# Moving the copy of the transposed row maxima from ScalarE to VectorE, with new due times in a planned sparse-and-full attention kernel

## The chip, the cores and the metric

One NeuronCore of one Trainium2 chip runs the whole program. The metric is the device time of one execution in microseconds (us), lower is better. TensorE (PE), VectorE (DVE), ScalarE (ACT), GpSimd (POOL) and the queue of SyncE (SP), which issues the transfers, each work through their own list of instructions in order and meet through semaphores.

## The reference

The input is x of 2 x 1024 x 128. Two stages follow each other, each ending in a layer norm without weights (shortened):

```python
x = _layernorm(x + block_sparse_attention(x))     # 16 heads of 8; blocks of 64: first and last query block
                                                  # see all keys, the others first, last and three near blocks
# second stage
hn = _layernorm(x) * ln1_g + ln1_b
x2 = x + full_attention(hn) @ wo + bo             # 16 heads of 8, all 1024 keys
hn2 = _layernorm(x2) * ln2_g + ln2_b
idx = argmax(hn2 @ gate_w + gate_b)               # top 1 of 8 experts, 128 -> 512 -> 128, relu
x = _layernorm(x + x2 + expert[idx](hn2))
```

## The kernel before, in words

**Units.** Both attention layers are cut into 16 units: one of the 2 batches by a pair of heads. Layer 0 (sparse) has units 0 to 15, layer 1 (full) units 16 to 31; units 8 to 15 and 24 to 31 are of the second batch. Each unit is computed twice over. First come its MAX steps: PE multiplies queries by keys into a PSUM buffer, and DVE takes the largest score of each query row (L935, into NM). Then the maxima are subtracted inside a second product of keys by queries: GpSimd splits NM into three bf16 parts (kind MS, L691 to L697, into MS), PE transposes them (kind MT, L1171 to L1175), ACT copies the transposed 48 x 128 tile from PSUM to MT (L783 to L787), and SP issues two small transfers of MT into the three extra rows of QKT (L541 to L546). The EXP steps (PE L1213, ACT L782) then yield the probabilities PR, and the AV steps (PE L1166) multiply them with V into PO. After every second unit ACT copies PO to OS (kind OE), PE transposes it, and DVE normalises (kind OT, L947 and L949).

**Sizes.** In layer 0 a unit has 10 MAX steps (the first two of 1024 columns, six of 2 x 320, two of 256) and 14 EXP tiles in 10 steps. In layer 1 it has 16 MAX steps of 1024 columns and 32 EXP tiles in 16 steps. PE interleaves a MAX step with the EXP step of an earlier unit that follows it in the list (`scores`): this pair is called a beat here. It waits for all that the MAX product needs at its first instruction, so the EXP product of the beat waits with it.

**The order.** `plan` gives every step a due time in planned us and sorts; each engine then walks the same list and does its own part of each step. Due times set only the order on each engine; they are not a timer. Ties go by the second number. Within one engine nothing overtakes. A MAX step of layer 0 is 0.9 planned us after the last, one of layer 1 is 1.2. The lines that matter here:

```python
early = 11.5 if v % UNITS else 3.0
acts += [(max(max_at[v] - early, START - 1.0 + 0.1 * v), 7, "LOAD", li, u, 0)]
acts += [(max_at[v + 1] + 0.6, 2, "MS", li, u, 0), (max_at[v + 1] + 2.2, 2, "MT", li, u, 0)]
```

**PSUM rings.** What DVE reads from PSUM goes through RB, a ring of two buffers of 1024 columns; what ACT reads goes through EX, a ring of three of 512. A step takes the next buffer in the order of the list. Before PE writes the buffer of item n of the RB ring (`claim`), it waits until DVE has read item n - 2; on the EX ring, until ACT has read item n - 3. `ring_tables` puts each kind on a ring by BY_DVE and BY_ACT (L277, L278).

**The loads.** LOAD (SP, L514 to L535) issues two transfers that bring a unit's queries and keys from QS to QKT. At the first unit of a layer and batch (units 0, 8, 16, 24) it first waits for the semaphore that GpSimd raises when the projections of that batch are split into bf16 parts (kinds P1 to P4, L629 to L645, four pieces). It also waits for the EXP steps of the unit four before, since QKT has four places. Kind V (L673 to L683) is GpSimd's copy of V for a unit v; it waits until the AV steps of unit v - 2 are done.

**Between the layers.** While the second batch of layer 0 runs, the first batch of layer 1 is made ready: RES adds, SUM (DVE, L884, L887) gives mean and variance, ROOT (GpSimd, L476 to L479, twelve small steps), SCALE (GpSimd, L662, 128 rows at a time), XT (PE transposes, L1103), PJQ and PJV (PE projections, L1116 and L1120), P1 to P4. NORM_STEPS and QKV_STEPS list these with offsets; `between` turns an offset t into t0 + pace x t. The second batch of layer 1 is made ready during layer 1's first batch in the same way.

**After attention** come the routing, the expert loop and the last norm. The change touches nothing there.

Of the kernel before, what the change touches and what calls it, by code (L numbers as in the profile page):

```python
# [14 lines left out]
BF16 = mybir.dt.bfloat16  # L15

P = 128
# [3 lines left out]
TT = SEQ // P  # L21
# [3 lines left out]
PAIRS = H // 2  # L25
# [188 lines left out]
def between(steps, li, b, t0, pace=1.0):  # L214

    return [(t0 + pace * t, 9, kind, li, b, k) for kind, k, t in steps]


def plan(layers):


    beats, max_at = [], []
    t = START
    for v in range(2 * UNITS):
        n = 2 * len(layers[v // UNITS].max_acts)
        max_at.append(t)
        beats += [t + i * UNIT_LEN[v // UNITS] / n for i in range(n)]
        t += UNIT_LEN[v // UNITS]
    max_at.append(t)
    beats += [t + 1.1 * i for i in range(60)]  # L230
    acts, exp_at, exp_end, i = [], [], [], 0
    for v in range(2 * UNITS):
        li, u = divmod(v, UNITS)
        L = layers[li]
        n = 2 * len(L.max_acts)
        acts += [(max_at[v] + j * UNIT_LEN[li] / n, 3, "MAX", li, u, divmod(j, 2)) for j in range(n)]
        early = 11.5 if v % UNITS else 3.0
        acts += [(max(max_at[v] - early, START - 1.0 + 0.1 * v), 7, "LOAD", li, u, 0)]
        acts += [(max_at[v + 1] + 0.6, 2, "MS", li, u, 0), (max_at[v + 1] + 2.2, 2, "MT", li, u, 0)]
        first = min(j for j, at in enumerate(beats) if at >= max_at[v + 1] + LEAD - 0.5)  # L240
        i = max(i, first + first % 2)
        exp_at.append(beats[i])
        ready = {}
        for j, steps in enumerate(L.exp_acts):
            for h in (1, 0):
                acts.append((beats[i], 4, "EXP", li, u, (j, h)))


                i += 3 if v == UNITS - 1 and h and j in (1, 3) else 1
            for e in steps:  # L250
                for late in range(3):
                    ready[e, late] = beats[i + 1 + late] + 0.4
        acts += [(ready[gr["last"], gr.get("late", 1)], 5, "AV", li, u, g) for g, gr in enumerate(L.av_groups)]
        exp_end.append(ready[L.av_groups[-1]["last"], L.av_groups[-1].get("late", 1)] + 0.2)
        if u % 2:
            acts += [(exp_end[v] + 0.5, 6, "OE", li, u // 2, 0), (exp_end[v] + 2.2, 6, "OT", li, u // 2, 0)]
    for v in range(2 * UNITS):
        li, u = divmod(v, UNITS)
        acts += [(exp_end[v - 2] + 0.1 if v > 1 else 12.5 + 0.1 * v, 8, "V", li, u, 0)]
    acts += between(FIRST_STEPS, 0, 0, 0)  # L260
    acts += between(QKV_STEPS, 0, 1, START + 6, 1.3)
    acts += [(START + 30, 9, "FOLD", 1, 0, 0)]
    acts += between(NORM_STEPS, 1, 0, exp_end[PAIRS - 1] + 2.5)
    acts += between(QKV_STEPS, 1, 0, exp_end[PAIRS - 1] + 13.5, 0.95)
    acts += between(NORM_LATE, 1, 0, exp_end[PAIRS - 1] + 42, 1.5)
    acts += between(NORM_STEPS, 1, 1, exp_end[UNITS - 1] + 10, 2.6)
    acts += between(QKV_STEPS, 1, 1, exp_end[UNITS - 1] + 46, 2.4)
    acts += between(NORM_LATE, 1, 1, exp_end[UNITS - 1] + 130, 2)
    acts += between(POST_STEPS, 2, 0, exp_end[UNITS + PAIRS - 1] + 4, 1.5)
    acts += between(POST_STEPS, 2, 1, exp_end[2 * UNITS - 1] + 100, 1)  # L270
    acts.sort(key=lambda a: a[:2])
    return [a[2:] for a in acts]
# [1 line left out]

BY_DVE = ("MAX", "OT", "PJV", "WO", "GATE", "FOLD")  # L277
BY_ACT = ("MT", "XT", "CT", "NT", "PJQ")  # L278


def ring_tables(acts, layers):
# [14 lines left out]
def build(nc, x, Wq, bq, Wk, bk, Wv, bv, ln1_g, ln1_b, ln2_g, ln2_b, fwq, fbq, fwk, fbk, fwv, fbv, fwo, fbo,  # L296
# [4 lines left out]
    with ExitStack() as ctx:  # L301
# [149 lines left out]
        def bank(key):  # L451

            return RB[DRING[key] % NR] if key in DRING else EX[ARING[key] % NE]
# [275 lines left out]
        def _(act):  # L729
# [6 lines left out]
            def do(kind, li, u, k):  # L736
                v = UNITS * li + u
                if kind == "EXP" and not scaled[0]:
                    act.wait_ge(s_small, 16 * 12)
                    act.wait_ge(s_b, 16 * 4)  # L740
                    nc.scalar.mul(BQK[:, 1, 0:1], BQK[:, 1, 0:1], SCALE).then_inc(s_bscaled, 1)
                    nc.scalar.mul(WF[:, 0:HS], WF[:, 0:HS], SCALE).then_inc(s_wready, 1)
                    scaled[0] = True
                if kind in ("XT", "CT", "NT"):
                    ps = bank((kind, li, u, k))
                    wait_filled(act, (kind, li, u, k))
                    q = 2 * u + k
                    nc.scalar.copy(XT[:, q * 512:(q + 1) * 512], ps[:]).then_inc(s_aread, 1)  # L748
                if kind == "PJQ":
                    ps = bank((kind, li, u, k))[:, 0:512]  # L750
                    wait_filled(act, (kind, li, u, k))
                    w, half = k
                    i = piece(li, u, k)
                    bias = BQK[:, li, w:w + 1]
                    if (li, u, i) == (0, 0, 0):
                        act.wait_ge(s_b0, 16 * 2)
                        nc.scalar.mul(BQK[:, 0, 0:1], BQK[:, 0, 0:1], SCALE).then_inc(s_bscaled, 1)
                        act.wait_ge(s_bscaled, 1)
                    if (li, u) == (0, 0):
                        nc.scalar.activation(part(u, w, (Q_HI, K_HI)[w][0], half), ps, ACT.Identity,  # L760
                                             bias=bias).then_inc(s_hi, 1)
                    else:
                        n = 4 * (2 * li + u - 1) + i
                        if n >= 4:
                            act.wait_ge(s_split4, 5 * (n - 4) + 3)
                        if li == 1 and i == 0:
                            for j in range(NQ):
                                act.wait_ge(s_load[j], 32 * ((u + 1) * PAIRS // NQ))
                        nc.scalar.activation(part(u, w, (Q_HI, K_HI)[w][0], half), ps, ACT.Identity, bias=bias)  # L769
                        nc.scalar.activation(TQ[i][:], ps, ACT.Identity, bias=bias).then_inc(s_aread, 1)  # L770
                if kind == "EXP":
                    j, h = k
                    for e in LAYERS[li].exp_acts[j]:
                        n = LAYERS[li].exp_steps[e]["n"]
                        at = before(NX, v) + e
                        if at >= RING:
                            old = at - RING
                            ov = old // NX[0] if old < UNITS * NX[0] else UNITS + (old - UNITS * NX[0]) // NX[1]
                            act.wait_ge(s_av, before(NAV, ov) + av_group_of(ov // UNITS, old - before(NX, ov)) + 1)
                        key = (kind, li, u, (e, h))  # L780
                        wait_filled(act, key)
                        nc.scalar.activation(PR[:, at % RING, h, 0:n], bank(key)[:, 0:n], ACT.Exp).then_inc(s_aread, 1)  # L782
                if kind == "MT":  # L783
                    ps = bank((kind, li, u, k))
                    wait_filled(act, (kind, li, u, k))
                    wait(act, s_mrow[v % 2], 32 * (v // 2))
                    nc.scalar.copy(MT[v % 2][:], ps[:].bitcast(BF16)[0:6 * TT, 0:P]).then_inc(s_aread, 1)  # L787
                if kind == "OE":
                    pair = UNITS // 2 * li + u
                    act.wait_ge(s_av, before(NAV, 2 * pair + 2))  # L790
                    if pair:
                        wait_filled(act, ("OT",) + divmod(pair - 1, UNITS // 2) + (0,))
                    nc.scalar.copy(OS[:], PO[:]).then_inc(s_oe, 1)
# [25 lines left out]
        def _(dve):  # L819
# [23 lines left out]
            def do(kind, li, u, k):  # L843
# [82 lines left out]
                if kind == "MAX":  # L926
                    m, h = k
                    st = LAYERS[li].max_acts[m]
                    if k == (0, 0):
# [4 lines left out]
                    wait_filled(dve, (kind, li, u, k))  # L934
                    nc.vector.tensor_reduce(NM[v % 2][:, h, tiles[0]:tiles[-1] + 1], ps, AX_X, ALU.max,  # L935
                                            negate=True).then_inc(s_dread, 1)
                if kind == "OT":
                    pair = UNITS // 2 * li + u
                    b, p = divmod(u, PAIRS // 2)
# [121 lines left out]
        def _(pe):  # L1061
# [31 lines left out]
            def do(kind, li, u, k):  # L1093
# [77 lines left out]
                if kind == "MT":  # L1171
                    pe.wait_ge(s_split, 4 * (v + 1))
                    ps = claim((kind, li, u, k))
                    pe.transpose(ps[:].bitcast(BF16)[0:6 * TT, 0:P], MS[v % 2][:].rearrange("p h s t -> p (h s t)"),
                                 IDB[:]).then_inc(s_afill, 1)  # L1175
                if kind == "OT":
                    pe.wait_ge(s_oe, UNITS // 2 * li + u + 1)
                    ps = claim((kind, li, u, k))
# [114 lines left out]
```

## Time and profile before

| | us |
|---|---|
| three runs | 738.76, 752.18, 744.11 (median 744.11) |
| the profiled execution, its own time | 738.76 |
| its span, first to last instruction | 736.6 |
| layer 0, MAX and EXP beats | about 32 to 226 |
| layer 1, MAX beats | about 227 to 564 |
| last EXP and AV steps of layer 1 | to about 590 |
| routing, experts, last norm | 590 to 736.6 |

PE is the matmul engine and PEld its weight loads, which overlap it. A row of a timeline gives start and length in us, the engine, the line, the operation, what is written and read, the shapes, and, in brackets, how long the engine sat idle before it and on whom it waited. PEclk is the share of full clock that was granted to TensorE: 1.00 is 2.4 GHz, 0.50 is 1.2 GHz. Busy time of PE is modelled and near full even where PE waits a little.

### The profile page before, as it was taken

What the parts mean: (1) busy time and instruction counts of PE and PEld (TensorE: products, weight loads), DVE (VectorE), ACT (ScalarE), POOL (GpSimd) and SP (SyncE); (2) the same over time, 40 slices, a digit from 0 to 9 for tenths busy, and PEclk for the clock granted to TensorE, in tenths of its full rate; (3) what the DMA queues carried; (4) which work ended last, traced back from release to release, by engine and by line L of the source; (5) the groups of instructions that cost most, each with busy time, mean ns of one, the idle gap of its engine ahead of it and who ended that gap; (6) DMA issues with size and microseconds to landing.
All of it is one profiled execution on the core that took longest, in us unless ns stands there. A gap on an engine that the chain in (4) does not pass through costs nothing.

```text
span 736.6 us, 21102 instructions
## 1 busy us (share of the span) xinstructions
PE 592.9 (80%) x8552; PEld 285.1 (39%) x8552; DVE 535.4 (73%) x835; ACT 460.2 (62%) x871; POOL 216.0 (29%) x459
## 2 busy tenths in 40 slices
PE   4389999978996999899999997999999923059910
PEld 2244666655664432232322232232222223049910
DVE  4565788783685779988899999989996075037726
ACT  3026577755674368898899986889999900026602
POOL 9124611145570001512431300700000001725530
PEclk9557999997998779999999999999999975569965
DMA  3245233221222011111011111111110700130122
GB/s 100 36 60 97 33 48 45 39 39 24 28 29 37 13 15 25 23 25 18 7 23 23 24 23 23 24 18 17 21 17 22 239 0 4 48 107 28 34 80 57
DMA packets 28713, 28.99 MB, mean 39 GB/s; under 512 B 4848, under 2 KB 23824, under 8 KB 28624
## 3 DMA queue, kind: packets, MB, share of 16 engines
q1 hardware_dynamic: 27216, 24.83, 19.5%
q0 software_dynamic: 1408, 2.89, 1.2%
q8 instruction: 65, 1.06, 0.6%
q14 instruction: 24, 0.20, 0.1%
HBM read 9.21 MB, written 5.53 MB: 20 GB/s over the span
## 4 chain that ended last, share of the span: by engine, by line
PE 56%; DVE 19%; issue 11%; POOL 5%; DMA 4%; ACT 2%; SPq 1%; POOLq 0%; ACTq 0%; DVEq 0%
PE PO L1166 22%; PE RB L1205 19%; DVE NM L935 11%; PE EX L1213 4%; PE EX L1116 2%; DMA QKT<-QS 2%; POOL sorted_rows L705 2%; PE RB L1257 2%; POOL results L725 1%; PE EX L1264 1%; PE EX L1103 1%; PE RB L1120 1%; DVE ST L884 1%; PE RB L1154 1%; ACT PR L782 1%
## 5 line engine op out<-in xcount | busy, mean ns | idle before, releaser
L935 DVE TENSOR_REDUCE NM<-RB 128x1 f32<-128x1024 f32 (+2 forms) x416 | 422.4, 1063 | 84.7 <-PE RB L1205 72.2
L782 ACT ACTIVATE PR<-EX 128x512 f32<-128x512 f32 x736 | 390.3, 583 | 100.8 <-PE EX L1213 95.4
L1205 PE MATMUL RB<-QKT 48*64 48x128 bf16 (+4 forms) x1600 | 241.6, 313 | 32.7 <-DVE NM L935 19.1
L1166 PE MATMUL PO<-PR,VB 128*32 128x128 f32 (+1 forms) x4160 | 251.0, 333 | 7.0 <-issue 5.7
L1213 PE MATMUL EX<-QKT 51*64 51x128 bf16 (+4 forms) x2048 | 238.4, 272 | 1.6
L1166 PEld LDWEIGHTS PO<-PR,VB 128*32 128x32 f32 x4160 | 93.7, 110 | 124.9 <-ACT PR L782 75.7
L1205 PEld LDWEIGHTS RB<-QKT 48*64 48x64 bf16 (+1 forms) x1600 | 70.7, 108 | 165.0 <-DVE NM L935 88.6
L1213 PEld LDWEIGHTS EX<-QKT 51*64 51x64 bf16 (+1 forms) x2048 | 83.4, 107 | 30.2 <-ACT PR L782 21.2
L681 POOL COPY VB<-VST 128x128 f32<-128x128 f32 (+1 forms) x64 | 18.7, 291 | 167.3 <-PE PO L1166 161.4
L691 POOL CAST MS<-NM 128x16 bf16<-128x16 f32 x32 | 6.3, 198 | 193.9 <-DVE NM L935 156.9
L810 ACT COPY QS<-QS 128x1156 f32 x12 | 13.8, 1155 | 57.7 <-DVEq L1023 42.9
L748 ACT COPY XT<-EX 128x512 f32<-128x512 f32 x16 | 9.3, 586 | 50.6 <-PE EX L1103 32.6
L705 POOL DMA_INDIRECT sorted_rows<-HN,POS x16 | 16.9, 1054 | 63.0 <-DVE POS L1002 58.4
L1243 PE MATMUL EX<-IDF,QKT 128*128 128x128 f32 x24 | 5.2, 379 | 34.1 <-DMA QKT<-sorted_rows 33.8
L725 POOL DMA_INDIRECT results<-PR,ID x24 | 23.6, 982 | 25.3 <-DVE PR L1037 12.8
L947 DVE RECIPROCAL RS<-RB 128x32 f32<-128x32 f32 x16 | 5.6, 352 | 26.8 <-PE RB L1180 26.8
L1013 DVE COPY PR<-EX 128x512 f32<-128x512 f32 x6 | 4.1, 691 | 26.1 <-PE EX L1243 25.9
L815 ACT ACTIVATE X<-X,NMR,RD 128x128 f32<-128x128 f32 x11 | 4.4, 481 | 29.2 <-DVE NMR L1054 29.2
L662 POOL TENSOR_SCALAR HN<-X,MV,RD 128x128 f32<-128x128 f32 x24 | 18.8, 797 | 0.1
L1031 DVE TENSOR_SCALAR PR<-RB,QS 128x128 f32<-128x128 f32 x48 | 13.1, 343 | 6.3 <-PE RB L1257 6.1
L1243 PEld LDWEIGHTS EX<-IDF,QKT 128*128 128x128 f32 x24 | 4.0, 198 | 35.2 <-DMA QKT<-sorted_rows 34.8
L769 ACT ACTIVATE QS<-EX,BQK 128x512 bf16<-128x512 f32 x12 | 8.2, 687 | 14.3 <-PE EX L1116 13.0
(168 smaller groups left out, 503.7 us busy)
## 6 DMA issues: line engine op xcount, KB each, us to landing
QKT<-QS SPq DMA_DIRECT2D x64, 192.0 KB
QS<-in_L_ffn_w_dram SPq DMA_DIRECT2D x1, 2048.0 KB, 9.4
QS<-in_L_ffn_w_dram SPq DMA_DIRECT2D x4, 512.0 KB, 9.8
sorted_rows<-CTX SPq DMA_DIRECT2D x3, 516.0 KB, 10.2
QKT<-sorted_rows SPq DMA_DIRECT2D x3, 516.0 KB, 5.5
QKT<-MT SPq DMA_DIRECT2D x64, 6.0 KB
CTX<-results SPq DMA_DIRECT2D x2, 512.0 KB, 4.9
X<-_attn_hidden_states_dram SPq DMA_DIRECT2D x2, 384.0 KB, 3.9
```

What stands on the lines that cost most here:

```text
L662: nc.gpsimd.tensor_scalar(dst[:, g, :], X[:, g, :], MV[:, t, 0:1], RD[:, root + t:root + t + 1], ALU.subtract, ALU.mult).then_inc(s_norm, 1)
L681: nc.gpsimd.tensor_copy(VB[v % 2][lo:hi, i, :, :, 16 * (v % 2):16 * (v % 2) + D], src[lo:hi]).then_inc(s_v, 1)
L705: pool.indirect_dma_start(out=XS, out_offset=bass.IndirectOffsetOnAxis(ap=POS[:, g:g + 1], axis=0), in_=HN2[:, g, :], in_offset=None).then ...
L725: pool.indirect_dma_start(out=YS, out_offset=bass.IndirectOffsetOnAxis(ap=ID1[i][:], axis=0), in_=YT[i], in_offset=None).then_inc(s_back[i ...
L782: nc.scalar.activation(PR[:, at % RING, h, 0:n], bank(key)[:, 0:n], ACT.Exp).then_inc(s_aread, 1)
L810: nc.scalar.copy(WC[i].unsqueeze(1), WA[:, bass.ds(e, 1), :]).then_inc(s_wc, 1)
L935: nc.vector.tensor_reduce(NM[v % 2][:, h, tiles[0]:tiles[-1] + 1], ps, AX_X, ALU.max, negate=True).then_inc(s_dread, 1)
L1116: ins = pe.matmul(ps, W[:, k[0] * HS:(k[0] + 1) * HS], XT[:, g0 * P:(g0 + 4) * P], start=True, stop=True)
L1166: ins = pe.matmul(PO[r:r + 32, o:o + cn], VB[v % 2][:, L.kinds.index(kd), t, h, :], PR[:, (before(NX, v) + e) % RING, h, c0:c0 + cn], star ...
L1205: ins = pe.matmul(spread(ps[r0:r1, c:c + of[1] * of[3]], of), columns(v, h, 0, ROWS6, (l0, 1, 0, ln)), columns(v, h, 1, ROWS6, of), start= ...
L1213: ins = pe.matmul(spread(ps[r0:r1, c:c + of[1] * of[3]], of), columns(xv, xh, 1, ROWS9, (l0, 1, 0, ln)), columns(xv, xh, 0, ROWS9, of), st ...
L1257: ins = pe.matmul(TB[i][:, f * P:(f + 1) * P], WC[i][:, f * P:(f + 1) * P], XST[:, bass.ds(n * P, P)], start=True, stop=True)
```

## The change

It moves the copy of the transposed maxima (kind MT) from ACT to DVE. MT thereby leaves the EX ring of three and joins the RB ring of two. MT is due at 2.6 instead of 2.2 planned us after the start of the next unit. LOAD of a layer's first unit is due 1.0 instead of 3.0 ahead of its first MAX. Five groups of steps that make layer 1 ready get later starts and slower paces.

```diff
@@ plan
-        early = 11.5 if v % UNITS else 3.0
+        early = 11.5 if v % UNITS else 1.0
-        acts += [(max_at[v + 1] + 0.6, 2, "MS", li, u, 0), (max_at[v + 1] + 2.2, 2, "MT", li, u, 0)]
+        acts += [(max_at[v + 1] + 0.6, 2, "MS", li, u, 0), (max_at[v + 1] + 2.6, 2, "MT", li, u, 0)]
...
-    acts += between(NORM_STEPS, 1, 0, exp_end[PAIRS - 1] + 2.5)
-    acts += between(QKV_STEPS, 1, 0, exp_end[PAIRS - 1] + 13.5, 0.95)
-    acts += between(NORM_LATE, 1, 0, exp_end[PAIRS - 1] + 42, 1.5)
-    acts += between(NORM_STEPS, 1, 1, exp_end[UNITS - 1] + 10, 2.6)
-    acts += between(QKV_STEPS, 1, 1, exp_end[UNITS - 1] + 46, 2.4)
+    acts += between(NORM_STEPS, 1, 0, exp_end[PAIRS - 1] + 2.5, 1.2)
+    acts += between(QKV_STEPS, 1, 0, exp_end[PAIRS - 1] + 16, 1.1)
+    acts += between(NORM_LATE, 1, 0, exp_end[PAIRS - 1] + 48, 1.5)
+    acts += between(NORM_STEPS, 1, 1, exp_end[UNITS - 1] + 12, 3)
+    acts += between(QKV_STEPS, 1, 1, exp_end[UNITS - 1] + 54, 2.5)
@@ rings
-BY_DVE = ("MAX", "OT", "PJV", "WO", "GATE", "FOLD")
-BY_ACT = ("MT", "XT", "CT", "NT", "PJQ")
+BY_DVE = ("MAX", "MT", "OT", "PJV", "WO", "GATE", "FOLD")
+BY_ACT = ("XT", "CT", "NT", "PJQ")
@@ scalar engine
-                if kind == "MT":
-                    ps = bank((kind, li, u, k))
-                    wait_filled(act, (kind, li, u, k))
-                    wait(act, s_mrow[v % 2], 32 * (v // 2))
-                    nc.scalar.copy(MT[v % 2][:], ps[:].bitcast(BF16)[0:6 * TT, 0:P]).then_inc(s_aread, 1)
@@ vector engine, after MAX
+                if kind == "MT":
+                    ps = bank((kind, li, u, k))
+                    wait_filled(dve, (kind, li, u, k))
+                    wait(dve, s_mrow[v % 2], 32 * (v // 2))
+                    nc.vector.tensor_copy(MT[v % 2][:], ps[:].bitcast(BF16)[0:6 * TT, 0:P]).then_inc(s_dread, 1)
@@ tensor engine, kind MT
-                                 IDB[:]).then_inc(s_afill, 1)
+                                 IDB[:]).then_inc(s_dfill, 1)
```

## Rows read from the trace of the kernel before

**Rows 1.** The page: busy time of each engine

```profile
PE 592.9 (80%) x8552; PEld 285.1 (39%) x8552; DVE 535.4 (73%) x835; ACT 460.2 (62%) x871; POOL 216.0 (29%) x459
```

**Rows 2.** Busy time in two stretches (PE, PEld, DVE, ACT, POOL; PEclk, DMA share, GB/s)

```profile
25.00:226.00 201.00, 172.65 (x4325) 111.44 (x4325) 136.75 (x198) 116.75 (x241) 79.83 (x178) 0.87 0.31 45
226.00:564.00 338.00, 321.56 (x3486) 101.36 (x3490) 311.20 (x320) 279.85 (x534) 66.45 (x153) 0.96 0.14 20
```

**Rows 3.** Groups of instructions, shapes kept apart (busy us, mean ns, idle before)

```profile
L935 DVE TENSOR_REDUCE NM<-RB 128x1 f32<-128x1024 f32 x288 | 333.7, 1215 | 54.0 <-PE RB L1205 45.3 <-POOL MS L695 7.2 <-POOL MS L697 1.2
...
L935 DVE TENSOR_REDUCE NM<-RB 128x1 f32<-128x256 f32 x32 | 12.5, 418 | 6.6 <-PE RB L1205 6.5
...
L787 ACT COPY MT<-EX 48x128 bf16<-48x128 bf16 x32 | 8.1, 253 | 6.2 <-PE EX L1174 6.2
```

**Rows 4.** Timeline of DVE, 396 to 440 us, layer 1

```profile
396.65 35.27 DVE L935 TENSOR_REDUCE NM<-RB 128x1 f32<-128x1024 f32 x31
432.15 1.22 DVE L935 TENSOR_REDUCE NM<-RB 128x1 f32<-128x1024 f32 x1 [0.23 <-PE RB L1205]
...
434.07 1.23 DVE L935 TENSOR_REDUCE NM<-RB 128x1 f32<-128x1024 f32 x1
```

**Rows 5.** Timeline of PE, 400 to 440 us, layer 1

```profile
401.55 0.39 PE L1205 MATMUL RB<-QKT 48*128 48x512 bf16 x1
...
406.28 0.39 PE L1205 MATMUL RB<-QKT 48*128 48x512 bf16 x1
...
407.39 0.39 PE L1205 MATMUL RB<-QKT 48*128 48x512 bf16 x1
...
433.43 0.39 PE L1205 MATMUL RB<-QKT 48*128 48x512 bf16 x1 [0.16 <-DVE NM L935]
```

**Rows 6.** Timeline of PE at two unit starts of layer 0

```profile
97.11 0.24 PE L1174 MATMUL EX<-IDB,MS 128*48 128x128 bf16 x1
97.54 0.24 PE L1205 MATMUL RB<-QKT 48*64 48x128 bf16 x1 [0.19 <-DVE NM L935]
...
97.77 0.24 PE L1205 MATMUL RB<-QKT 48*64 48x192 bf16 x1
...
107.97 0.64 PE L1166 MATMUL PO<-PR,VB 128*32 128x128 f32 x12 [0.41 <-issue]
```

**Rows 7.** Timeline of DVE at the first of them

```profile
97.41 0.81 DVE L935 TENSOR_REDUCE NM<-RB 128x2 f32<-128x640 f32 x1
```

**Rows 8.** Timeline of PE, 163 to 168 us, before the first transposes for layer 1

```profile
163.84 0.63 PE L1166 MATMUL PO<-PR,VB 128*32 128x128 f32 x16
167.32 0.90 PE L1103 MATMUL EX<-IDF,HN 128*128 128x128 f32 x3 [2.85 <-POOL HN L662]
```

**Rows 9.** Timeline of GpSimd, 158 to 168 us

```profile
163.01 1.00 POOL L681 COPY VB<-VST 128x128 f32<-128x128 f32 x3
164.12 3.92 POOL L662 TENSOR_SCALAR HN<-X,MV,RD 128x128 f32<-128x128 f32 x5
```

**Rows 10.** Busy time in short stretches (columns as in rows 2)

```profile
167.00:178.00 11.00, 10.68 (x142) 6.20 (x146) 3.20 (x5) 5.10 (x10) 4.22 (x9) 0.55 0.28 38
...
243.00:260.00 17.00, 15.68 (x183) 6.93 (x175) 12.40 (x11) 4.54 (x10) 1.12 (x5) 0.66 0.15 20
```

**Rows 11.** Timeline of GpSimd, 364 to 404 us, last split of the second batch

```profile
384.27 1.16 POOL L639 TENSOR_TENSOR QS<-TQ,QS 128x512 bf16<-128x512 f32 x1
...
386.35 0.62 POOL L644 COPY QS<-QS 128x512 bf16<-128x512 bf16 x1
392.64 0.30 POOL L681 COPY VB<-VST 128x128 f32<-128x128 f32 x1 [5.67 <-PE PO L1166]
```

**Rows 12.** Timeline of SP, 380 to 410 us

```profile
386.99 1.52 SPq L533 DMA_DIRECT2D QKT<-QS  x2
404.39 1.56 SPq L545 DMA_DIRECT2D QKT<-MT  x2
```

**Rows 13.** Chain that ended last, 214 to 232 us: start of layer 1

```profile
218.83 8.03 DMA QKT<-QS
```

## The prediction

> **What bounds the kernel now.** I read the page first, then busy time by stretch, then the groups of instructions, then timelines at the places where the change acts. The page [rows 1] shows PE busy 592.9 us of 736.6, DVE 535.4, ACT 460.2; such means hide stages, so [rows 2] splits them. In layer 1's 338 us DVE is busy 311.2 (92%), ACT 279.9 (83%), PE 321.6 in modelled time. In layer 0's 201 us DVE is busy only 68%, ACT 58%, and PE 86%.
>
> Layer 1 in detail: DVE runs 31 MAX steps without a gap in 35.27 us [rows 4], which is (35.27 - 1.22) / 30 = 1.135 us each. PE could do a beat, MAX with EXP and its AV steps, in 407.39 - 406.28 = 1.11 us [rows 5]. So DVE sets the pace and PE is only 2% behind it; ACT has slack. Layer 0 is set by PE, except at the start of each unit, where two long MAX steps of 1.2 us [rows 3] leave DVE behind and PE waits for a buffer [rows 6]. The change thus takes 32 copies from the engine with most slack and gives them to the tightest one.
>
> **Part 1: ACT loses the copy.** 32 x 253 ns = 8.1 us of ACT busy time [rows 3]. ACT is not late where they stand: its mean wait before them is 6.2 / 32 = 0.2 us and it is 17% idle in layer 1. MT also leaves the EX ring of three, which can spare PE a wait on ACT. Worth between 0 and 0.25 us each, 0 to 8 us; I take 0, since DVE or PE sets the pace.
>
> **Part 2: DVE gains it.** No row shows DVE copying this tile. ACT's 253 ns for it is the low end; a DVE pass over 256 columns of PSUM is 418 ns [rows 3], the high end. Between DVE's 1215 ns at 1024 and 418 at 256 columns lies 1.04 ns a column, so 128 columns would be 418 - 133 = 285 ns, which I take. 15 copies in busy layer 1 would be 4.3 us (3.8 to 6.3). But these copies lie under something longer:
>
> **Part 3: the ring.** With two buffers, the MAX step that follows MT must be written where the MAX step before MT was read. PE can then no longer fill one while DVE reads the other. The trace has this pattern already, at OT, which uses RB too: the MAX of 432.15 ends at 433.37, PE starts the next one at 433.43, 0.06 us later, and DVE starts it at 434.07, 0.64 us after that [rows 4, 5]. From MAX to MAX that is 1.92 us instead of 1.135: the bubble is 0.78 us, and MT's 0.285 lies inside it. In layer 1 MT now stands after the third MAX of the next unit (2.6 against beats at 2.4 and 3.6; it was at 2.2). Where PE sets the pace the price is about 0.5: PE needs 1.22 + 0.7 = 1.9 from fill to fill instead of 1.11 and some 0.3 that MT costs it today. I count 10 boundaries of saturated DVE at 0.73 (a few hundredths are lost there today) and 5 slower ones at 0.5: 7.3 + 2.5 = 9.8 us. Below, 0: PE work behind it could hide all; above, 15 x 0.78 = 11.7 us.
>
> In layer 0 MT keeps its place, between the third and fourth MAX (2.6 is still below 2.7). PE today starts the fourth at 97.54 [rows 6]. With MT in the ring it must wait until the third is read, 97.41 + 0.81 = 98.22 [rows 7], plus 0.06: 98.28, so 0.74 us later. At every second boundary PE waits anyway, 0.41 us, for ACT's copy of PO before its first AV, at 107.97 [rows 6], which leaves 0.3. Seven at 0.74 and seven at 0.3, less about 0.3 for the first, slow units: 7.0 us (0 to 10.4 if all pay 0.74).
>
> **Part 4: the LOAD and later MT.** LOAD is now due at 160 instead of 158 for unit 16. SP's list has only LOAD and MT, and its neighbours are MT of unit 14 (154.6) and of unit 15 (163.6): the order stays, so nothing changes. For unit 0 the other term of max() decides. MT in layer 1 is read some 1.6 us later than now, behind the third MAX; SP, which holds the two row transfers and behind them the next LOAD, follows. Today MT's transfers are issued at 404.39 for 1.56 us [rows 12]. The unit's first EXP is in the seventh beat, four beats behind MT, which is 4.5 us; transfers issued for 1.56 us leave almost 3 for landing. No wait is counted; up to 0.5 us a boundary, 7.5 us, if they land late.
>
> **Part 5: making layer 1 ready, first batch.** Today PE sits idle 2.85 us before the first transposes of the normalised rows, for GpSimd's SCALE [rows 8]. GpSimd is late because the V copy of 1.00 us stood before SCALE [rows 9]. The last SUM moves from 116.0 to 117.0, one MAX later (+1.1 us); ROOT moves from 117.0 to 118.2, behind the V copy of 117.6, so that falls into idle time (-1.0). XT moves from 122.0 to 124.5, three beats of about 1 us later in PE's list. SCALE is ready at the same time, and PE arrives 3 us later: the 2.85 us go. After this wait the granted clock was 0.55 of full over 167 to 178 us [rows 10], mostly 1.2 GHz. Those 11 us hold PE at 10.7 busy; some 5.5 of work at 2.4 GHz took 11, and part was hidden, so I put 4 us on the clock. Part 5 gives -6.9 us, between 0 (the chain of SCALE is late anyway) and -8.4.
>
> The Trainium skill (TensorE: Matmul & The Clock Gate, Part 1) says that the array's default is half clock and that recent matmul activity is what releases it. By that page, removing a wait pays twice, and a new wait costs twice; the trace agrees at 167 us.
>
> **Part 6: second batch.** This is where a new wait comes. The last split (P4) is due at 245.6 + 2.5 x 26.4 = 311.6 instead of 237.6 + 2.4 x 26.4 = 301.0. V of unit 23 is due at 305.7, between the two. Today P4 ends at 386.97, LOAD of unit 24 is issued at 386.99 [rows 11, 12], so it is GpSimd that lets it go, and V follows at 392.64, having waited 5.67 us for AV steps. After the change P3 (308.6) and P4 stand behind V: 392.94 + 2.7 (P3's 1.16, P4's two parts, as between 384.27 and 386.97 [rows 11]) = 395.6. The LOAD takes 0.8 for its first issue and 8.03 from the second to landing [rows 13]: 404.4. PE wants the first MAX of unit 24 at 401.55 [rows 5]. New wait: 2.9 us, in which PE's EXP waits too and DVE runs dry. It is as long as the one removed, so clock may be lost again: 0 to 4 us, I take 2. Part 6: +4.9, between 0 (a faster landing) and 6.9. The other moved steps only trade places between beats: 0, within 1 us either way. Split pieces of the first batch end at due 153.5, before MT of unit 14, so LOAD of unit 16 stays behind MT as today.
>
> **The sum.** Against the profiled execution: 738.8 + 9.8 + 7.0 - 6.9 + 4.9 = 753.6, or +14.8 us. That execution was the fastest of the three; their median is 744.1. I add the difference to the median: 758.9, rounded down to 758 because some bubbles may meet waits that exist already.
>
> **Rivals.**
> *The bubble is covered.* PE finds enough other work (AV steps, LDWEIGHTS ahead) and the lighter EX ring repays the rest; then only parts 5 and 6 stay: 744.1 - 6.9 + 4.9 = 742, and 737 if the LOAD lands in time. For it: PE's share of wait in layer 0 is small. Against it: a MAX cannot be filled before its buffer is read, and the OT pattern pays 0.78 now. It decides on the spacing of the third and fourth MAX of a unit: 1.13 if true, 1.9 if not. Not slower than before.
> *The clock.* The new wait at unit 24, with emptier PE at each boundary, brings half clock for a stretch such as 243 to 260 us, at 0.66 [rows 10], with PE 92% busy: 17 us at two thirds cost some 6, twice that with one at layer 0. Part 5 fails too: 744.1 + 16.8 + 4.9 + 8 = 774.
> *Late rows.* MT's transfers land after the EXP beat wants them: 758 + 7.5 = 766.
> *Faster.* The covered bubble together with full clock over 243 to 260 (-6) and the split in time (-5): 742 - 11 = 731, a little less at best.
>
> **Chances.** Forecast 0.50, covered bubble 0.23, clock 0.14, late rows 0.08, faster 0.05. A measurement of this kernel tells about 2% from no change, that is 729 to 759. The forecast's own range is 750 to 765, half of it above 759. Slower by over 2%: 0.23 of the forecast, 0.14, 0.06: 0.43. Faster by over 2%: 0.05. Within: 0.52. The range that should hold 8 in 10 is 738 to 771.
>
> **What would show it.** Right: L935 spaced 1.9 us between third and fourth MAX in layer 1, once a unit, with PE waiting for NM; in layer 0 a wait of PE near 0.9 instead of 0.19 behind L1174; MT on DVE near 0.29 us; no wait of 2.85 at L1103 and full clock behind it; PE idle near 3 us on QKT<-QS at unit 24, with V ahead of the last split on GpSimd. Wrong: spacing of 1.13 at MT; a LOAD of unit 24 issued before V of unit 23; the wait at L1103 still there. ACT busy should be 8 us less and change nothing.

## The result, and the profile after

The changed kernel takes 770.81 us (median of five runs, 760.42 to 775.32) against 744.11 before: ratio 1.029, 95% interval 1.023 to 1.035, slower. Medians here are of all runs, while ratios and their intervals rest on the faster runs of each kernel alone, so that a ratio is not the quotient of two medians. Forecast was 758 within 738 to 771. The profiled execution after took 761.14 us, its span is 759.4; before, 738.76 and 736.6. So the traces differ by 22.8 us and the medians by 26.7, where the forecast had 14.8.

The profile's page after, busy time of each engine, to be held against [rows 1]:

```profile
PE 599.0 (79%) x8552; PEld 284.5 (37%) x8552; DVE 541.5 (71%) x867; ACT 455.8 (60%) x839; POOL 215.4 (28%) x459
```

DVE has 32 instructions more and ACT 32 fewer, and 6.1 us of busy time went one way, 4.4 the other. Neither is near 22.8: the time was lost between instructions. Busy time by stretch (PE, PEld, DVE, ACT, POOL; PEclk, DMA share, GB/s), the first two against [rows 2], the third against [rows 10]:

```profile
25.00:228.00 203.00, 169.72 (x4325) 110.19 (x4325) 139.95 (x213) 114.92 (x226) 78.11 (x176) 0.89 0.31 44
228.00:587.00 359.00, 330.83 (x3485) 102.71 (x3485) 314.15 (x336) 277.14 (x518) 67.78 (x155) 0.93 0.14 19
167.00:178.00 11.00, 10.70 (x283) 7.26 (x283) 6.82 (x11) 6.69 (x14) 9.26 (x23) 0.84 0.19 25
227.00:244.00 17.00, 14.70 (x225) 8.50 (x229) 9.30 (x11) 5.82 (x11) 2.44 (x5) 0.51 0.20 28
308.00:316.00 8.00, 7.74 (x56) 1.33 (x53) 4.88 (x6) 3.83 (x8) 1.50 (x7) 0.57 0.28 36
```

Layer 0 takes 2 us more, layer 1 takes 21 (359 against 338), with the same work and a lower granted clock (0.93 against 0.96). The stretch at 167 us went from 0.55 to 0.84, as hoped for. Of the two later ones, near 1.2 GHz, the first is longer than before (226.6 to 243.6 us against 224.7 to 231.5), the second is new. The groups with shapes apart, against [rows 3]:

```profile
L930 DVE TENSOR_REDUCE NM<-RB 128x1 f32<-128x1024 f32 x288 | 334.8, 1217 | 69.5 <-PE RB L1205 60.1 <-POOL MS L695 9.0
...
L936 DVE COPY MT<-RB 48x128 bf16<-48x128 bf16 x32 | 6.5, 204 | 3.9 <-PE RB L1174 3.9
...
L1174 PE MATMUL RB<-IDB,MS 128*48 128x128 bf16 x32 | 7.4, 230 | 13.8 <-DVE NM L930 13.8
```

A MAX step is as long as it was (1217 against 1215 ns; it is L930 now, L935 before), the copy costs 204 ns, and PE now waits 13.8 us in all for DVE before the 32 transposes.

**The bubble.** DVE and then PE of the changed kernel at a unit start of layer 1 (timelines, 391 to 402 and 396 to 399 us), against [rows 4, 5]:

```profile
390.49 6.87 DVE L930 TENSOR_REDUCE NM<-RB 128x1 f32<-128x1024 f32 x6
397.27 0.20 DVE L936 COPY MT<-RB 48x128 bf16<-48x128 bf16 x1
398.05 4.62 DVE L930 TENSOR_REDUCE NM<-RB 128x1 f32<-128x1024 f32 x4 [0.58 <-PE RB L1205]
```

```profile
396.37 0.22 PE L1174 MATMUL RB<-IDB,MS 128*48 128x128 bf16 x1 [0.57 <-DVE NM L930]
...
397.42 0.39 PE L1205 MATMUL RB<-QKT 48*128 48x512 bf16 x1 [0.26 <-DVE NM L930]
```

Read them together. The third MAX ends at 397.36, PE writes that buffer again at 397.42, and DVE can read it at 398.05: the 0.06 and 0.64 us of the OT pattern, within 0.01. From third to fourth MAX it is 1.91 us. The copy at 397.27 lies in front of DVE's 0.58 us of idleness. Layer 0, PE, 99.5 to 100.3 us, against [rows 6]:

```profile
99.57 0.22 PE L1174 MATMUL RB<-IDB,MS 128*48 128x128 bf16 x1 [0.45 <-DVE NM L930]
...
100.21 0.24 PE L1205 MATMUL RB<-QKT 48*64 48x128 bf16 x1 [0.42 <-DVE NM L930]
```

PE waits 0.45 and 0.42 us where it waited 0.19 in all. The boundaries into units 5 to 10 cost 0.24 to 0.35 us where the unit is odd and 0.56 to 0.73 where it is even, by the start of their first MAX.

**Where the time went.** I took from each trace when DVE starts the first MAX of each unit. After minus before, in us:

```
unit  11     12     13     16     17     19     20     23     24     28     29     31
      5.99   1.09  -1.39   1.30   6.05   5.27   9.94  10.77  14.40  17.21  20.82  22.37
```

Up to unit 11 the boundaries lose 6 (4.6 when the same kernel was traced again, e12 below). Units 11 to 13, where the first batch is made ready, give back 7.4. Then in layer 1 four boundaries, into units 17, 20, 24 and 29, lose 4.75, 4.67, 3.63 and 3.61: 16.7 of layer 1's 21.1. The other eleven lose 4.4, among them gains (0.83 into unit 19, 0.89 into 21) and losses (2.26 into 23) where moved steps changed units. The forecast had one such place.

*First batch.* GpSimd, 158 to 172 us, against [rows 9]:

```profile
163.72 0.99 POOL L681 COPY VB<-VST 128x128 f32<-128x128 f32 x3 [0.58 <-PE PO L1166]
...
166.57 0.21 POOL L476 TENSOR_TENSOR SD<-RD 128x16 f32<-128x16 f32 x1 [1.87 <-DVE RD L836]
...
170.19 2.36 POOL L662 TENSOR_SCALAR HN<-X,MV,RD 128x128 f32<-128x128 f32 x3
```

V goes ahead of ROOT, SCALE is ready in time for the moved transposes, and no wait stands before L1103 any more.

*Into unit 24.* GpSimd (376 to 420), SP's queue (395 to 420) and PE (415.5 to 418), against [rows 11, 12, 5]:

```profile
404.22 0.29 POOL L681 COPY VB<-VST 128x128 f32<-128x128 f32 x1 [5.81 <-PE PO L1166]
404.48 1.16 POOL L639 TENSOR_TENSOR QS<-TQ,QS 128x512 bf16<-128x512 f32 x1
405.57 1.04 POOL L642 COPY QS<-QS 128x1024 bf16<-128x1024 bf16 x1
406.55 0.61 POOL L644 COPY QS<-QS 128x512 bf16<-128x512 bf16 x1
```

```profile
407.19 1.52 SPq L533 DMA_DIRECT2D QKT<-QS  x2
```

```profile
416.02 0.39 PE L1205 MATMUL RB<-QKT 48*128 48x512 bf16 x1 [2.82 <-DMA QKT<-QS]
```

V has waited 5.81 us for AV steps with P3 and P4 behind it; the split ends at 407.16, the LOAD is issued at 407.19 and PE waits 2.82 us for it.

*Into unit 20* is what I had not seen. DVE, 303 to 310 us, and PE, 307 to 309.5:

```profile
302.62 2.34 DVE L930 TENSOR_REDUCE NM<-RB 128x1 f32<-128x1024 f32 x2
304.88 0.48 DVE L879 BATCH_NORM_STATS2 ST<-X 128x6 f32<-128x128 f32 x2
...
306.29 0.17 DVE L836 TENSOR_SCALAR RD<-SD 128x16 int32<-128x16 int32 x1
306.37 2.35 DVE L930 TENSOR_REDUCE NM<-RB 128x1 f32<-128x1024 f32 x2
308.64 0.20 DVE L936 COPY MT<-RB 48x128 bf16<-48x128 bf16 x1
```

```profile
307.73 0.22 PE L1174 MATMUL RB<-IDB,MS 128*48 128x128 bf16 x1 [2.07 <-DVE NM L930]
```

The first row holds the last MAX of unit 18 and the first of unit 19. The slower pace of the second NORM group puts the last SUM and the root's guess, 1.5 us of DVE, between the first MAX and the second of unit 19. MT, in the ring now, is written where the second MAX was read, so PE waits 2.07 us at it, and the granted clock is 0.57 over 308 to 316. The spacings of MAX steps show what that costs: 2.62 us around the moved steps, which e1 (below), with MT outside the ring, has too; then 2.34, 1.97, 1.98 and 1.83 us where e6 (below), at full clock, has 1.91 and three times 1.13.

*Into unit 29.* GATE (L1154), another RB item, stands behind MT, and half clock lasts from 509.9 to 516.7. The order alone does not make 3.61 us: e6, e7 and e11 have it too, with PE's same short waits (0.39 us at MT, 0.35 at GATE), and lose 2.1 to 2.2 with 3.4 us of half clock. e9, MT in the ring and no half clock there, loses 0.60; e1 and e3, MT outside the ring and 3.4 us of half clock, lose 1.4 and 1.5. So the step's price follows the half clock; what brings it at this place is open.

### The profile page after: what moved, and what is told of

It reads as the page before. It is cut to its first block, busy times and chain, and to the rows that moved or that the text cites. A ratio compares the mean times of both kernels' runs of the same rounds, so it can differ in the third digit from the quotient of the medians.

```text
span 759.4 us, 21102 instructions
## 1 busy us (share of the span) xinstructions
PE 599.0 (79%) x8552; PEld 284.5 (37%) x8552; DVE 541.5 (71%) x867; ACT 455.8 (60%) x839; POOL 215.4 (28%) x459
## 4 chain that ended last, share of the span: by engine, by line
PE 40%; DVE 33%; issue 13%; DMA 5%; POOL 5%; ACT 1%; SPq 1%; POOLq 0%; ACTq 0%; DVEq 0%
DVE NM L930 24%; PE PO L1166 14%; PE RB L1205 13%; PE EX L1213 3%; DMA QKT<-QS 3%; PE EX L1116 2%; POOL sorted_rows L705 2%; PE RB L1257 2%; POOL results L725 1%; PE EX L1264 1%; DVE ST L879 1%; PE EX L1103 1%; PE RB L1120 1%; PE RB L1154 1%; PE RB L1180 1%
## 5 line engine op out<-in xcount | busy, mean ns | idle before, releaser
L930 DVE TENSOR_REDUCE NM<-RB 128x1 f32<-128x1024 f32 (+2 forms) x416 | 424.9, 1065 | 100.8 <-PE RB L1205 86.3
L1205 PE MATMUL RB<-QKT 48*64 48x128 bf16 (+4 forms) x1600 | 246.0, 318 | 42.3 <-DVE NM L930 26.2
L1166 PE MATMUL PO<-PR,VB 128*32 128x128 f32 (+1 forms) x4160 | 255.2, 338 | 4.3 <-issue 3.5
L805 ACT COPY QS<-QS 128x1156 f32 x12 | 13.8, 1155 | 57.5 <-DVEq L1023 42.9
L1174 PE MATMUL RB<-IDB,MS 128*48 128x128 bf16 x32 | 7.4, 230 | 13.8 <-DVE NM L930 13.8
L769 ACT ACTIVATE QS<-EX,BQK 128x512 bf16<-128x512 f32 x12 | 8.3, 690 | 15.0 <-PE EX L1116 14.8
```

The source lines that it names most:

```text
L805: nc.scalar.copy(WC[i].unsqueeze(1), WA[:, bass.ds(e, 1), :]).then_inc(s_wc, 1)
L1166: ins = pe.matmul(PO[r:r + 32, o:o + cn], VB[v % 2][:, L.kinds.index(kd), t, h, :], PR[:, (before(NX, v) + e) % RING, h, c0:c0 + cn], star ...
L1205: ins = pe.matmul(spread(ps[r0:r1, c:c + of[1] * of[3]], of), columns(v, h, 0, ROWS6, (l0, 1, 0, ln)), columns(v, h, 1, ROWS6, of), start= ...
```

## The experiments

All ratios are against the kernel before, run in the same job (medians there 743.62, 742.43 and 742.05 us), with 95% intervals.

**Due times alone** (e1). The kernel before with all new due times; MT stays with ACT and in EX.

```diff
-        early = 11.5 if v % UNITS else 3.0
+        early = 11.5 if v % UNITS else 1.0
-        ... (max_at[v + 1] + 2.2, 2, "MT", li, u, 0)]
+        ... (max_at[v + 1] + 2.6, 2, "MT", li, u, 0)]
 # and the five calls of between() as in the change
```

> All new due times, but ACT keeps the copy of MT in the ring of three. Ring theory: the third to fourth MAX spacing is back at 1.13 us in layer 1 and 0.73 in layer 0; the first batch gains 7 us, the new wait for LOAD at unit 24 (3.6 us in the trace after) stays, and moved SUM steps cost little, so 740 to 746 us. Rival, the due times carry the loss: 760 us or more.

746.47 us, 1.009 [1.004, 1.015]. The spacing is back at 1.13 and 0.73 us, and the wait of unit 24 stays (DVE, 380 to 386 us, six steps with 5.65 us from first to last; PE, 395 to 402 us):

```profile
379.87 6.87 DVE L935 TENSOR_REDUCE NM<-RB 128x1 f32<-128x1024 f32 x6
```

```profile
398.95 0.60 PE L1205 MATMUL RB<-QKT 48*128 48x512 bf16 x1 [2.84 <-DMA QKT<-QS]
```

So the due times together gain nothing: by the interval they cost a little, and the trace is 3.2 us longer. The bubble is none of theirs.

**The copy and the ring alone** (e2). The kernel before with old due times.

```diff
-BY_DVE = ("MAX", "OT", "PJV", "WO", "GATE", "FOLD")
-BY_ACT = ("MT", "XT", "CT", "NT", "PJQ")
+BY_DVE = ("MAX", "MT", "OT", "PJV", "WO", "GATE", "FOLD")
+BY_ACT = ("XT", "CT", "NT", "PJQ")
 # the copy under DVE, s_dfill after the transpose, as in the change
```

> Only the copy goes to DVE and its ring; every due time as before (MT at 2.2). Ring theory: spacing around MT grows by 0.78 us in layer 1 and 0.66 in layer 0, some 16 to 20 us in all: 760 to 766 us. Rival, the due times carry the loss: 746 us at most. Rival, the ring costs only because MT was moved to 2.6: under 752 us.

758.36 us, 1.028 [1.016, 1.040]. DVE, 385 to 392 us; MT (due 2.2) stands a beat earlier here:

```profile
384.01 3.47 DVE L930 TENSOR_REDUCE NM<-RB 128x1 f32<-128x1024 f32 x3
387.41 0.21 DVE L936 COPY MT<-RB 48x128 bf16<-48x128 bf16 x1
388.18 4.62 DVE L930 TENSOR_REDUCE NM<-RB 128x1 f32<-128x1024 f32 x4 [0.57 <-PE RB L1205]
```

From unit 20 to unit 31 this kernel falls back by 7.8 us, 0.71 a boundary. The ring by itself makes the kernel slower, by some 15 us of median; its one trace is only 8.2 us longer than that of before, as it has less half clock in layer 1 (the boundaries into 17 and 18 gain 3.9 us).

**First batch alone** (e3), in the kernel before.

```diff
-    acts += between(NORM_STEPS, 1, 0, exp_end[PAIRS - 1] + 2.5)
-    acts += between(QKV_STEPS, 1, 0, exp_end[PAIRS - 1] + 13.5, 0.95)
-    acts += between(NORM_LATE, 1, 0, exp_end[PAIRS - 1] + 42, 1.5)
+    acts += between(NORM_STEPS, 1, 0, exp_end[PAIRS - 1] + 2.5, 1.2)
+    acts += between(QKV_STEPS, 1, 0, exp_end[PAIRS - 1] + 16, 1.1)
+    acts += between(NORM_LATE, 1, 0, exp_end[PAIRS - 1] + 48, 1.5)
```

> Only the later due times of the first batch (NORM 1.2, QKV 16 and 1.1, NORM_LATE 48). My theory: PE's 2.85 us wait before the transposes is gone and with it the half clock behind it, so 7 us less than before: 737 us, ratio 0.99. Rival: the wait only moves, ratio 1.00.

738.52 us; 1.003 [0.996, 1.011], not told from no change by its time. The trace is plainer: from unit 11 to 13 it gains 7.3 us on the kernel before (1.8 of them are lost again up to unit 16), and two windows (columns as above, PEclk third from the end) show the clock around the place:

```profile
162.00:170.00 8.00, 7.06 (x156) 4.72 (x160) 4.91 (x7) 2.73 (x6) 6.67 (x18) 0.57 0.06 12
167.00:178.00 11.00, 10.35 (x244) 7.27 (x241) 6.93 (x9) 7.87 (x17) 6.81 (x14) 0.89 0.30 41
```

A half-clock stretch remains, but it ends by 170 instead of 177 us.

**Three copies for one** (e4), in the changed kernel; two of them go to tiles that nobody reads.

```diff
+                    for i in range(2):
+                        nc.vector.tensor_copy(SCR[2 * (v % 2) + i][:], ps[:].bitcast(BF16)[0:6 * TT, 0:P])
                     nc.vector.tensor_copy(MT[v % 2][:], ps[:].bitcast(BF16)[0:6 * TT, 0:P]).then_inc(s_dread, 1)
```

> The changed kernel with DVE copying each MT tile three times, twice into spare tiles. Ring theory: the copies lie under PE's refill (0.64 us), so third to fourth MAX stays at 1.91 to 2.0 us in layer 1, and the time within 3 us of the changed kernel (771 us, ratio 1.03). Rival, DVE's own work is the price: two more copies of about 0.2 us at 31 boundaries, spacing 2.3 us, 783 us, ratio 1.045.

770.18 us, 1.044 [1.033, 1.056], which is the changed kernel's own time within the scatter. DVE, 396 to 404 us:

```profile
395.44 3.47 DVE L931 TENSOR_REDUCE NM<-RB 128x1 f32<-128x1024 f32 x3
398.83 0.34 DVE L938 COPY SCR<-RB 48x128 bf16<-48x128 bf16 x2
399.09 0.21 DVE L939 COPY MT<-RB 48x128 bf16<-48x128 bf16 x1
399.61 4.62 DVE L931 TENSOR_REDUCE NM<-RB 128x1 f32<-128x1024 f32 x4 [0.31 <-PE RB L1208]
```

The idle time before the next MAX shrinks from 0.58 to 0.31 us and the spacing stays 1.91: where the copy is hidden, it costs nothing, even three times over. From unit 17 to unit 31 this trace and that of the changed kernel fall back alike, by 16.3 us.

**MT due at 2.2 again** (e5), in the changed kernel.

```diff
-        ... (max_at[v + 1] + 2.6, 2, "MT", li, u, 0)]
+        ... (max_at[v + 1] + 2.2, 2, "MT", li, u, 0)]
```

> The changed kernel with MT due at 2.2 again, ahead of the third MAX of layer 1. The parts alone (ring 15 us, due times 3 us) leave 9 us of the changed kernel's loss over. Theory, the later MT meets the SUM steps and the slow clock behind them: 761 to 764 us, no wait of 2 us at MT in unit 19 and no half clock over 308 to 315 us. Rival, the excess comes from elsewhere: 771 us.

764.26 us, 1.036 [1.027, 1.044]. The 1.91 us move from the third spacing to the second; into unit 20 it saves 1.4 us. The theory missed in part: PE's long wait in unit 19 isn't gone but stands at the next MAX product (2.32 us at 312.44), with 3.4 us of half clock behind it. By its median it doesn't differ from the changed kernel.

**Second NORM group back** (e6), in the changed kernel.

```diff
-    acts += between(NORM_STEPS, 1, 1, exp_end[UNITS - 1] + 12, 3)
+    acts += between(NORM_STEPS, 1, 1, exp_end[UNITS - 1] + 10, 2.6)
```

> The changed kernel with the second batch's NORM_STEPS at 10 and 2.6 again. If the last SUM between first and second MAX of unit 19 makes PE wait at MT and brings the half clock there, unit 19 gives back the 4.7 us it lost: 766 us. Rival, SUM costs the same wherever it stands: 771 us.

PE at MT in unit 19, and a window around it:

```profile
306.14 0.22 PE L1174 MATMUL RB<-IDB,MS 128*48 128x128 bf16 x1 [0.57 <-DVE NM L930]
```

```profile
300.00:316.00 16.00, 13.23 (x142) 3.40 (x138) 15.22 (x16) 12.87 (x25) 8.54 (x24) 1.00 0.19 24
```

The wait of 2.07 us is the usual 0.57, the clock stays full, and the step into unit 20 costs 0.28 us instead of 4.67. This shows what made that step: the moved SUM, and with it the wait and the half clock behind it. Not all of the 4.4 us is won, though: the SUM's own 1.49 us now stands in unit 18, and the step into unit 19 loses them again. Over both it is 2.9 us, the price of the slow stretch; from unit 16 to 31 the trace is 3.0 us better. The time, 767.22 us, 1.043 [1.033, 1.053], doesn't show it: that is less than medians of six runs tell here.

**Second QKV group back** (e7), in the changed kernel.

```diff
-    acts += between(QKV_STEPS, 1, 1, exp_end[UNITS - 1] + 54, 2.5)
+    acts += between(QKV_STEPS, 1, 1, exp_end[UNITS - 1] + 46, 2.4)
```

> The changed kernel with the second batch's QKV_STEPS at 46 and 2.4 again, so that the last split stands ahead of V of unit 23. Theory: LOAD of unit 24 is issued before it is wanted, PE's wait for it goes, 3 to 5 us less: 767 us. Rival, the wait only shows another one behind it: 771 us.

758.16 us, 1.030 [1.021, 1.039]. SP's queue, 395 to 420 us:

```profile
400.30 1.56 SPq L545 DMA_DIRECT2D QKT<-MT  x2
401.96 1.52 SPq L533 DMA_DIRECT2D QKT<-QS  x2
```

GpSimd's V comes at 407.02, behind the split and behind this LOAD. PE's wait for it is gone; the step into unit 24 is 0.81 us instead of 3.63. The order of V and P4 is the cause, as the forecast said. SUM is as moved here, and PE waits 2.07 us at MT in unit 19 again, but only 3.4 us of half clock follow instead of 6.8, and the step into unit 20 is 3.84: the wait does not fix how long the clock stays down.

**Both second-batch groups back** (e11), and **the changed kernel again** (e12), in one job.

> The changed kernel with both groups of the second batch at their old due times. If the excess of 9 us over the sum of the parts is the second batch's steps meeting the ring, units 19 to 24 give back 4.4 + 3 us and more: 758 to 761 us, about e2's 758. Rival, the excess sits at the start of layer 1 (units 16 and 17) and stays: 764 us.

> The changed kernel itself, once more beside the others: 765 to 773 us if chip and hour do not matter, ratio 1.03 to 1.04.

e11, with the edits of e6 and e7 together, 757.47 us, 1.017 [1.009, 1.024]; e12, the changed kernel without an edit, 764.71, 1.031 [1.023, 1.038]. The second batch's due times thus cost 7.2 us of median, and 5.7 in the traces from unit 16 to 31. Units 19 to 24 give back 3.5 of them, less than the 7.4 expected, and units 25 and 29 the rest; the rival holds as well, since the 4.75 us into unit 17 stay. e12 repeats the trace of after: from unit 16 to unit 31 its steps agree within 0.05 us each. Ahead of unit 16 they don't: after has 1.3 us more, in its steps into units 3 and 11. Differences of that size in layer 0 between two traces mean nothing.

**Ring or engine?** The change moves two things at once. e9: MT in RB, ACT copies, and DVE passes the buffer on with a memset of one column. e10: MT in EX, DVE copies, and ACT passes it on with a copy of one column. Both have the old due times.

```diff
 # e9: BY_DVE, BY_ACT and s_dfill as in the change
-  nc.scalar.copy(MT[v % 2][:], ps[:]...).then_inc(s_aread, 1)
+  nc.scalar.copy(MT[v % 2][:], ps[:]...).then_inc(s_tok, 1)
+  dve.wait_ge(s_tok, v + 1)
+  nc.vector.memset(TOK[:, 0:1], 0.0).then_inc(s_dread, 1)
 # e10: the rings as before
+  nc.vector.tensor_copy(MT[v % 2][:], ps[:]...).then_inc(s_tok, 1)
+  act.wait_ge(s_tok, v + 1)
+  nc.scalar.copy(TOK[:, 1:2], IDF[:, 0:1]).then_inc(s_aread, 1)
```

> Due times of before. PE writes the transposed maxima to the RB ring as in the change, but ACT copies them; DVE only waits for ACT and hands the buffer on with a one-column memset. Ring theory: the engine that copies does not matter, the gap between two MAX steps around MT is 1.91 us or a little more in layer 1 (ACT may be late), 1.39 in layer 0, and the time is that of e2, 758 us, or a few us more. Rival, DVE's copy is the price: back near 744 us and 1.13 us.

> Due times of before. The transposed maxima stay in the EX ring, but DVE copies them; ACT waits for DVE and hands the buffer on with a one-column copy. Ring theory: no refill, so around MT two MAX steps stand 1.13 + 0.2 = 1.3 to 1.4 us apart, some 3 to 4 us over layer 1, and ACT's wait may add a little: 746 to 751 us. Rival, DVE's copy is the price: 758 us. Unknown: how long ACT stands for DVE; if that holds PE back, layer 0 shows it.

e9: 765.89 us, 1.031 [1.024, 1.038]. DVE, 394 to 400 us:

```profile
392.92 2.35 DVE L936 TENSOR_REDUCE NM<-RB 128x1 f32<-128x1024 f32 x2
395.22 0.06 DVE L940 MEMSET TOK<- 128x1 f32 x1
395.97 4.62 DVE L936 TENSOR_REDUCE NM<-RB 128x1 f32<-128x1024 f32 x4 [0.69 <-PE RB L1209]
```

With 0.06 us of work on DVE instead of a copy the spacing is 1.91 all the same, and from unit 17 to 31 the trace falls back by 9.1 us, 0.65 a boundary. e10: 745.05 us, 1.006 [1.002, 1.009]. DVE, 387 to 393 us:

```profile
386.13 3.48 DVE L934 TENSOR_REDUCE NM<-RB 128x1 f32<-128x1024 f32 x3
389.52 0.21 DVE L940 COPY MT<-EX 48x128 bf16<-48x128 bf16 x1
389.65 3.60 DVE L934 TENSOR_REDUCE NM<-RB 128x1 f32<-128x1024 f32 x3
```

Here DVE does the work, and the spacing is 1.26; from unit 17 to 31 the trace falls back by 2.3 us, 0.17 a boundary. Its ACT waits 23.4 us in all for the buffer to be passed, and still the whole costs only 0.6%. The ring is the price; the engine that copies is a small part of it at most.

**A version that beats both** (e8). The first batch's due times (the QKV group at pace 0.95 instead of 1.1), and LOAD of a layer's first unit earlier in SP's list, ahead of MT of unit 14.

```diff
-        early = 11.5 if v % UNITS else 3.0
+        early = 11.5 if v % UNITS else 9.0
-    acts += between(QKV_STEPS, 1, 0, exp_end[PAIRS - 1] + 13.5, 0.95)
+    acts += between(QKV_STEPS, 1, 0, exp_end[PAIRS - 1] + 16, 0.95)
 # first-batch NORM_STEPS and NORM_LATE as in e3
```

> The kernel before with the first batch's later due times (QKV at 16, pace 0.95) and LOAD of unit 16 due 9 us ahead, so that it passes MT of unit 14 in SP's list. The first alone gave 738.5 us. Theory: PE's wait of 4.4 us for this LOAD at the start of layer 1 goes, and some half clock with it, 731 to 735 us. Rival, the LOAD is held by the EXP steps of unit 12 and lands no earlier: 738 us.

734.04 us, 0.991 [0.985, 0.997]: faster by somewhat under 1%. PE at unit 16 before, SP's queue around unit 16 in e8, and e8's group of PE's waits for such a LOAD (us, count, longest):

```profile
226.91 0.63 PE L1205 MATMUL RB<-QKT 48*64 48x512 bf16 x1 [4.42 <-DMA QKT<-QS]
```

```profile
206.36 1.52 SPq L533 DMA_DIRECT2D QKT<-QS  x2
...
210.86 10.28 SPq L545 DMA_DIRECT2D QKT<-MT  x4
```

```profile
PE RB L1205 <- DMA QKT<-QS: 8.2, 1, 8.2
```

The LOAD passes MT of unit 14, and PE's wait of 4.42 us for unit 16 is gone; only the one at the start of the kernel is left. At unit 31 the trace is 12.9 us ahead of before.

## Why the prediction came out as it did

Sign, place and mechanism of the main cost were right, and so was the new wait at unit 24. What the sum lacked is half clock at places where it had put none. The median of 770.81 lies 0.2 us inside the range of 738 to 771 and above the forecast's own 750 to 765; that it fell inside is luck, as the same kernel gave 764.71 in another job (e12).

- **Part 1** (ACT, 0 us): held. e10, where ACT waits 23.4 us, loses 0.6%. ACT's busy time fell by 4.4 us and not by the 8 of the copies, without effect on the sum.
- **Part 2** (the copy 0.285 us, hidden): 0.204 us, under the low end of 0.253 as well, and hidden in e4.
- **Part 3, layer 1** (9.8 us, 0.65 a boundary): right. 1.91 us of spacing as forecast, 0.71 a boundary with the ring alone (e2), 0.65 in e9. Against e1, which has the same due times, the changed kernel loses 0.58 to 0.82 at the eight boundaries with no long wait and no extra half clock in either (into 19, 21 to 23, 26, 28, 30 and 31), 0.70 on average: 10.5 for all fifteen.
- **Part 3, layer 0** (7.0): the spacing is 1.39 instead of 0.73. With the ring alone (e2) it is 4.3 us up to unit 11 and 1.3 from 13 to 16, so 5.6, and the boundaries cost more and less in turn as forecast (0.74 and 0.3; measured 0.56 to 0.73 and 0.24 to 0.35, units 5 to 10). The due times add 1.8 from 13 to 16 (e3). What the traces of after and e3 lose beyond that up to unit 11 stands at units 3 and 11, where two traces of one kernel differ by as much (1.14 and 1.44 in after, 0.66 and 0.62 in e12).
- **Part 4** (LOAD and late rows, 0): held; the weight loads that open a beat wait for MT's rows at eight places, 0.4 us at most and 3.3 in all, and no row shows a matmul that waits for them.
- **Part 5** (-6.9): -7.4 in the changed kernel, and -7.3 alone (e3). The place is not as separate as I had it: e2, e9 and e10, all with the old due times, gain 3.3 us between units 11 and 13 as well, and PE's wait at the transposes in e2 is 0.75 us instead of 2.85. On top of the ring the new due times are thus worth 4.1 there, so the hit is partly luck.
- **Part 6, the LOAD of unit 24** (wait of 2.9, and 2 for the clock): the wait is 2.82, and e7 removes it. Into unit 24 the place costs 3.63, the ring in it. The clock's part shows one step later: half clock from 417.7 to 421.1 us, and 1.48 into unit 25 (0.69 in e11).
- **Part 6, "the other moved steps only trade places between beats: 0, within 1 us"** is the step that failed. Over units 19 to 23 the changed kernel loses 4.7 us, 1.2 beyond the ring; e6, with the SUM back in its place, loses only 1.8 over the same units. Where the SUM stands is thus worth 2.9 us, not 0. I counted steps moved between beats by their own length, and did not ask which buffer is released behind them: with MT in RB, SUM and guess ahead of the second MAX hold up MT as well, and the slow clock follows PE's wait.
- **The clock rival** (774, chance 0.14) was right in part: half clock of 17 us behind unit 16, where the kernel before had 7, and shorter stretches into units 20, 25 and 29. The stretch that it named, 243 to 260 us, is in both kernels alike (17 us, from 248.6 before and from 253.9 after). Its other half, Part 5 failing, didn't happen.

Added up, against the traces, in us:

| | forecast | changed kernel |
|---|---|---|
| layer 0 | 0.1 | 1.3 (0.0 in e12) |
| layer 1: ring, 15 x 0.70 | 9.8 | 10.5 |
| LOAD of unit 24 and the clock behind it (into 24, 25) | 4.9 | 3.7 |
| long half clock behind unit 16 (into 17) | 0 | 4.05 |
| moved steps (into 19 to 23) | 0 | 1.2 |
| half clock at GATE (into 29) | 0 | 2.9 |
| the six other boundaries | 0 | -1.3 |
| layer 1 | 14.7 | 21.1 |

In layer 1 every row but the ring's own and the sum is without the ring's 0.70 a boundary. In the last of them (into 18, 26, 27, 28, 30, 31) units 18 and 27 show no price; at 27 before has 3.4 us of half clock (from 460.2 us) that the changed kernel has not. The largest terms that the forecast lacked are both half clock, and only the 1.2 (2.9 by e6) is traced to its cause.

The Trainium skill (TensorE: Matmul & The Clock Gate, Part 1) says that the array falls back to half rate when it has been idle and that activity releases it. At unit 19 the traces agree: a wait of 2.07 us is followed by 0.57, and without it (e6) the clock is 1.00. That a new wait costs twice, as I had drawn from it, holds here only loosely: behind the same 2.07 us e7 has half as much half clock.

**What stays open.** The long half-clock stretch behind unit 16 (226.6 to 243.6 us): in e4 to e7, e10, e11 and e12 one of 17 to 20 us stands there too, in before, e1, e2, e3 and e9 at most 7. All the long ones are of kernels in which DVE copies, but e2 is such a kernel as well, and e10 has neither MT in RB nor the new due times. PE's wait for the LOAD of unit 16, in front of it, doesn't decide either: it is 3.97 us in the changed kernel and 3.94 in e11 (17 us of half clock), 3.94 in e2 and 3.90 in e9 (3.4 us), 4.42 before (6.8 us). No experiment settles what brings it. The parts alone give 14.7 (e2) and 2.9 (e1), 17.6 us of median, against 26.7 for the whole (22.7 when it ran again); that the stretch behind unit 16, into a step of 4.75 us, makes part of the rest is an inference. By the ratios there is no rest at all: 2.8% and 0.9% for the parts against 2.9% and 3.1% for the whole. Single runs of the kernel before lie between 730 and 755 us; where in the kernel they differ, no run here shows, as it was traced once.

## What to carry to other kernels

Before a small item is put on another ring, count what PE may fill while the reader is busy. With two buffers here, an item between two long readings makes them follow each other at 1.91 us, the reading (1.22), the release (0.06) and the refill (0.64) one behind the other, instead of 1.135, whatever engine reads the item. When a due time moves, follow the step on every engine and ask which buffer is released behind it: V ahead of a split and SUM ahead of a MAX cost 5.7 us in the traces, the copies nothing. And judge a schedule's groups singly: of the five groups those of the first batch gain 7 us at their place in the trace (not told by the time, e3), and those of the second lose 6.

## What the runs showed of the hardware

DVE copies the 48 x 128 bf16 tile from PSUM in 204 ns, ACT in 253 [rows 3]; DVE's estimate from longer readings was 285. The Trainium skill (VectorE: DVE Perf Modes, Specifications) puts ScalarE closer to PSUM; for this tile the measurement says that DVE is the quicker (207 ns in e10, against ACT's 254 in e9, as well). A DVE instruction can start before the one in front ends by the record: MAX steps of 1.22 us follow each other at 1.135 us, and e10's copy of 0.21 us adds only 0.13 between two of them. And 1.5 us of DVE work ahead of a buffer that PE needs cost 2.9 us beyond itself (e6), since half clock followed.
